# Cross attention: the row of subtracted maxima reaches the score banks by copies instead of a matmul

### Which function is being tuned?

```python
def attention(x, cond, wq, wk, wv, wo, bo):        # B=8, Sq=256, 16 heads of 64
    q, k, v = x @ wq, cond @ wk, cond @ wv         # split into heads
    attn = softmax(einsum('bqhd,bkhd->bhqk', q, k) * 64 ** -0.5)
    return einsum('bhqk,bkhd->bqhd', attn, v) @ wo + bo

h = layernorm(x, g1, b1); x = attention(h, h, ...) + x
h = layernorm(x, g2, b2); x = attention(h, ctx_768, ...) + x
h = layernorm(x, g3, b3)
a, gate = split(h @ w_ff1 + b_ff1)
out = (a * gelu(gate)) @ w_ff2 + b_ff2 + x
```

### What was edited?

For pairs 2 to 63 of the cross attention the matmul with the ones is left out. After the four row transfers SyncE issues two more: one copies the row of 512 values onto partitions 0 to 15 of a buffer, the other copies these onto partitions 16 to 127. The buffers are two tiles that the self attention used and the cross attention doesn't. Copies from the buffer into the three score banks then give the start value: the first by VectorE at tile step 9 of the pair before, ahead of its low part, the second and third by ScalarE at steps 9 and 10, after its exponentials. Each waits for the exponentials that free the bank and for the buffer; TensorE waits for the copy and adds the scores. Pairs 0 and 1 keep the matmul.

```diff
--- before.py
+++ after.py
@@ -206,6 +206,12 @@
         dk_hi = flat(raw[:, 1:3]).bitcast(F32R)
         dk_lo = flat(w1[:])
 
+        mb = [t.rearrange("p a q c -> p (a q c)").bitcast(F32) for t in (zn_hi, zn_lo)]
+        FAN = 8
+        PLAIN = 2
+        SEED_BY = ('dve', 'act', 'act')
+        SEED_STEP = {0: 9, 1: 10, 2: 11}
+
         CT_A = 11
         ct32 = wt.rearrange("p a c d -> p (a c d)")[0:DC, SKP:SKP + CT_A * P]
         ct32_end = sb("ct32_end", [DC, (CT - CT_A) * P])
@@ -244,6 +250,9 @@
             sem(n) for n in ("wr_ready", "wr_done", "wk_done", "diff_done", "d_ready", "dhi_done", "dlo_done",
                              "kap_ready", "kap_done", "qr_ready", "qr_done"))
         c32_done, c32_diff = sem("c32_done"), sem("c32_diff")
+        seeded = [sem(f"seeded{t}") for t in range(NSB)]
+        mb_in = [sem(f"mb_in{k}") for k in range(2)]
+        mb_first = [sem(f"mb_first{k}") for k in range(2)]
         kap_in = [sem(f"kap_in{n}") for n in range(2)]
         d_in = [sem(f"d_in{n}") for n in range(4)]
         end_in = sem("end_in")
@@ -536,6 +545,20 @@
                     sp.dma_start(x_stat[i][DC:P, KAP_IN[n]].bitcast(F32),
                                  kap[QROWS * i:QROWS * i + QROWS, KAP_IN[n]].bitcast(F32)).then_inc(kap_in[n], 16)
 
+            def spread_row(pr):
+
+                sp.wait_ge(s["mrow_in"][pr.hp % st.nq], (pr.g // st.nq + 1) * 64)
+                dst, first = mb[pr.g % 2], P // FAN
+                src = ct_hi[AUG:AUG + 1, pr.bs % 2, m_row(pr)].bitcast(F32).rearrange("p (o c) -> p o c", o=1).to_broadcast([1, first, W])
+                sp.dma_start(dst[0:first], src).then_inc(mb_first[pr.g % 2], 16)
+
+            def spread_rest(pr):
+
+                dst, first = mb[pr.g % 2], P // FAN
+                sp.wait_ge(mb_first[pr.g % 2], 16 * (pr.g // 2))
+                src = dst[0:first].rearrange("p (o c) -> p o c", o=1).to_broadcast([first, FAN - 1, W])
+                sp.dma_start(dst[first:P], src).then_inc(mb_in[pr.g % 2], 16)
+
             def d_rows(b, n, parts=(x_old, x_new)):
 
                 sp.wait_ge(dhi_done, 4 * b + n + 1)
@@ -558,10 +581,16 @@
                     new = pr.hp == NP_ - 1 and not last
                     if after and pr.g > 0:
                         row(after)
+                    spread = after and after.g >= PLAIN
                     if new:
                         load_end(sp, pr.b + 1, (pr.bs + 1) % 2)
+                    if spread:
+                        spread_row(after)
+                    if new:
                         d_rows(pr.b + 1, 0)
                         d_rows(pr.b + 1, 1)
+                    if spread:
+                        spread_rest(after)
                     if after:
                         kap_rows(after, 0)
                     if after and pr.g == 0:
@@ -819,6 +848,12 @@
                 act.wait_ge(d_ready, b * 4 + n + 1)
                 copy(dk_hi[0:DC, dcols(n)], bank[0:DC, 0:dwidth(n)]).then_inc(dhi_done, 1)
 
+            def seed_scores(pr, t):
+
+                act.wait_ge(mb_in[pr.g % 2], 16 * (pr.g // 2))
+                act.wait_ge(S["cross"]["exp_done"], pr.g * CT + t - NSB + 1)
+                copy(s_ps[CROSS.bank(pr.g, t)][:], mb[pr.g % 2]).then_inc(seeded[t], 1)
+
             def kap_copy(pr, n, bank):
 
                 act.wait_ge(kap_ready, 4 * pr.g + n + 1)
@@ -889,6 +924,11 @@
                         ahead = tile_ahead(st, pr, t, LEAD_ACT, last)
                         if ahead:
                             exponentials(*ahead)
+                        after = pr.next(1, last)
+                        if st is CROSS and after and after.g >= PLAIN:
+                            n = t + LEAD_ACT + NSB - CT
+                            if n >= 0 and n < NSB and SEED_BY[n] == "act":
+                                seed_scores(after, n)
                         for what, arg in steps[t]:
                             if what == "z":
                                 z_parts(st, pr.b + 1, (pr.bs + 1) % 2, z_bank[st])
@@ -977,6 +1017,12 @@
                 v.tensor_tensor(out=dk_lo[0:DC, dcols(n)], in0=bank[0:DC, 0:dwidth(n)],
                                 in1=dk_hi[0:DC, dcols(n)].bitcast(F32), op=ALU.subtract).then_inc(dlo_done, 1)
 
+            def seed_scores(pr, t):
+
+                dve.wait_ge(mb_in[pr.g % 2], 16 * (pr.g // 2))
+                dve.wait_ge(S["cross"]["exp_done"], pr.g * CT + t - NSB + 1)
+                v.tensor_copy(s_ps[CROSS.bank(pr.g, t)][:], mb[pr.g % 2]).then_inc(seeded[t], 1)
+
             def context_copy(n, b, bank):
 
                 dve.wait_ge(S["cross"]["chi_done"], b * 4 + n + 1)
@@ -1176,6 +1222,11 @@
                     steps, nxt = plan(st, pr, last)
                     for t in range(st.nt):
                         ahead = tile_ahead(st, pr, t, LEAD_DVE, last)
+                        after = pr.next(1, last)
+                        if st is CROSS and after and after.g >= PLAIN:
+                            for n in range(NSB):
+                                if t == SEED_STEP[n] and SEED_BY[n] == "dve":
+                                    seed_scores(after, n)
                         if ahead:
                             low_part(*ahead)
                         for what, arg in steps[t]:
@@ -1604,15 +1655,17 @@
                         for n in range(4):
                             if t == DGROUPS[n][0]:
                                 pe.wait_ge(d_in[n], 16 * D_DMAS * (pr.b + 1))
-                    if t < NSB:
-
+                    if t < NSB and pr.g < PLAIN:
                         mm(dst[:], ones0[:], ct_hi[:, kp, m_row(pr)], start=True, stop=False)
+                    if t < NSB and pr.g >= PLAIN:
+
+                        pe.wait_ge(seeded[t], pr.g - PLAIN + 1)
 
                     for part, q in enumerate((q_hi, q_lo)):
                         for hh in range(PAIR):
                             h = slice(hh * SQ, hh * SQ + SQ)
                             ins = mm(dst[:, h], x_stat[2 * hh + part][:, c], q[:, k, h], start=False, stop=(part, hh) == (1, 1),
-                                     skip_group_check=t >= NSB)
+                                     skip_group_check=t >= NSB or pr.g >= PLAIN)
                     ins.then_inc(s["scores_ready"], 1)
 
                 def values(pr, t):
```

### Where does the old version spend its time?

The page is one execution under the profiler, slowest core; times in us unless marked ns, Lnnn a source line. Parts: engine busy times, 40 slices in busy tenths (PEclk is TensorE's granted clock), DMA queues, the critical chain, the costliest instruction groups (busy, mean ns, idle before and its releaser), DMA issues.

```text
span 1789.8 us, 32265 instructions
## 1 busy us (share of the span) xinstructions
PE 1768.4 (99%) x10746; PEld 1532.0 (86%) x10746; DVE 1453.7 (81%) x2907; ACT 1448.2 (81%) x3164; POOL 441.0 (25%) x487
## 2 busy tenths in 40 slices
PE   8999999999999999999999999999999999999999
PEld 7888888878888888888888888888888888888877
DVE  6777777778888888888888888888888888888864
ACT  4778888868888887888888888888888888888883
POOL 1343333312230241024102421241223022301001
PEclk9999999999999999999999999999999999999999
DMA  5000010221123213212421141114111411131110
GB/s 131 1 2 2 9 34 2 39 52 40 39 70 86 45 40 86 66 41 47 100 52 40 39 112 40 39 42 120 40 40 43 116 40 40 40 98 39 40 39 24
DMA packets 137250, 90.16 MB, mean 50 GB/s; under 512 B 100160, under 2 KB 113344, under 8 KB 137088
## 3 DMA queue, kind: packets, MB, share of 16 engines
q1 hardware_dynamic: 136672, 87.98, 22.1%
q10 hardware_dynamic: 416, 0.13, 0.0%
HBM read 11.08 MB, written 1.05 MB: 7 GB/s over the span
## 4 chain that ended last, share of the span: by engine, by line
PE 92%; DMA 2%; SPq 2%; DVE 1%; ACT 1%; issue 1%; POOL 0%; ACTq 0%; DVEq 0%; POOLq 0%
PE bank L1614 21%; PE bank L1640 11%; PE bank L1643 11%; PE bank L1641 11%; PE bank L1578 10%; PE bank L1534 6%; PE bank L1609 3%; PE bank L1367 3%; PE bank L1574 2%; PE bank L1555 2%; PE bank L1557 2%; PE bank L1556 2%; PE bank L1595 2%; DMA x_new<-wt 2%; PE bank L1596 1%; PE bank L1597 1%
## 5 line engine op out<-in xcount | busy, mean ns | idle before, releaser
L1172 DVE TENSOR_TENSOR p_lo<-p,p_hi 128x512 fp32r<-128x512 f32 (+1 forms) x960 | 688.6, 718 | 11.1 <-ACT p_hi L881 10.3
L1153 DVE TENSOR_REDUCE mxp<-bank 128x1 f32<-128x400 f32 (+1 forms) x1024 | 560.6, 569 | 143.1 <-PE bank L1578 132.1
L880 ACT ACTIVATE p<-bank 128x512 f32<-128x512 f32 x960 | 587.9, 612 | 16.9 <-PE bank L1614 14.3
L881 ACT ACTIVATE p_hi<-bank 128x512 fp32r<-128x512 f32 x960 | 596.3, 621 | 0.0
L1578 PE MATMUL bank<-ct_hi,q_hi 96*128 96x400 f32 (+1 forms) x1024 | 320.0, 353 | 2.7 <-DVE mxp L1153 2.6
L745 POOL TENSOR_TENSOR o_sum<-o_sb,o_sum 128x256 f32<-128x256 f32 x112 | 89.3, 798 | 942.2 <-ACT o_sb L847 942.2
L1640 PE MATMUL bank<-p_hi,cn_hi 128*97 128x512 f32 x768 | 312.1, 406 | 0.4 <-ACT u_sb L796 0.4
L1643 PE MATMUL bank<-p_lo,cn_hi 128*97 128x512 f32 x768 | 302.8, 394 | 0.2 <-DVE p_lo L1172 0.2
L1641 PE MATMUL bank<-p_hi,cn_lo 128*97 128x512 f32 x768 | 301.7, 393 | 0.0
L1614 PE MATMUL bank<-q_lo,a_both 128*128 128x256 f32 x832 | 234.0, 281 | 0.0
L1614 PE MATMUL bank<-q_hi,x_new 128*128 128x256 f32 x832 | 233.8, 281 | 0.0
(11 more groups left out here) (153 smaller groups left out, 2830.2 us busy)
## 6 DMA issues: line engine op xcount, KB each, us to landing
x_new<-wt SPq DMA_DIRECT2D x128, 112.0 KB, 2.2
a_both<-wt SPq DMA_DIRECT2D x128, 112.0 KB, 2.2
x_new<-wt SPq DMA_DIRECT2D x128, 96.0 KB, 2.1
a_both<-wt SPq DMA_DIRECT2D x128, 96.0 KB, 2.1
x_new<-raw SPq DMA_DIRECT2D x16, 384.0 KB, 5.2
a_both<-raw SPq DMA_DIRECT2D x16, 384.0 KB, 4.5
craw<-in_ctx SPq DMA_DIRECT2D x8, 576.0 KB
q_hi<-negm SPq DMA_DIRECT2D x256, 0.5 KB, 2.0
```

The lines of the kernel that those rows point to most:

```text
L880: nc.scalar.activation(p_32[0:kr, k, :], s_ps[bank][0:kr, :], ACT.Exp, scale=SCALE)
L881: nc.scalar.activation(p_hi[0:kr, k, :], s_ps[bank][0:kr, :], ACT.Exp, scale=SCALE).then_inc(s["exp_done"], 1)
L1153: v.tensor_reduce(mxp[:, k, n // 4, n % 4:n % 4 + 1], mx[n % len(mx)][:, 0:MXW[n % 4]], AX.X, ALU.max).then_inc(s["mx_read"], 1)
L1172: v.tensor_tensor(out=p_lo[0:kr, k, :], in0=p_32[0:kr, k, :], in1=p_hi[0:kr, k, :].bitcast(F32), op=ALU.subtract).then_inc(s["plo_done"], 1)
```

### What were the times without the change?

| | |
|---|---|
| median of 3 runs | 1791.03 us (1790.49 to 1791.81) |
| profiled execution, its own time | 1791.98 us, span 1789.8 us |
| TensorE busy | 1768.4 us, 99% of the span, 10746 matmuls |
| VectorE busy | 1453.7 us, 81% |
| ScalarE busy | 1448.2 us, 81% |
| chain that ended last | PE 92%; DMA 2%; SPq 2%; DVE 1%; ACT 1% |
| granted TensorE clock | full in every slice |

### Faster or slower?

Run time went down by 0.72%.

The changed kernel takes 1778.91 us (median of 4 runs, 1776.24 to 1780.27) against 1791.0 us; the ratio is 0.9928, with a 95% interval of 0.9913 to 0.9943. That is faster by 0.7%, or some 13 us, where 39 us were forecast; the time lies outside the range. The profiled execution took 1778.62 us, with a span of 1776.7 us.

What follows compares the result with a forecast made beforehand. TensorE was taken to bound the cross attention. From 1791 us, 43 us for the removed matmuls came off and 4 us at batch changes and the x_new wait were given back: 1752 us, range 1746 to 1767 us.

Steps and rivals of the forecast that it cites:

- The worth of the matmul: In the cross attention, 186 matmuls removed at 0.23 us to the next start each: 43 us, all on the path.
- 4 us given back at the batch changes: At seven batch changes, sharing the queue with transfers taking 5.6 us to land, and in the x_new wait: some 4 us lost.
- the wait for x_new: TensorE's wait, 5.6 us already before the change; with the seven batch changes, some 4 us were to be given back.
- the new transfers land in time for the copies: The two transfers should land some microseconds before VectorE's step 9, except at the seven batch changes.
- called the copies free: Per pair, ScalarE comes to about 19.8 us and VectorE to 19.9 us of 21.3 us; TensorE still bounds.
- a window of 22 us for a pair: In the cross attention a pair takes about 22 us, all of it TensorE busy at the full clock.
- The strongest rival: Spread late in every pair: 0.9 us lost against 0.69 us won in 62 pairs, 1804 us; slower by over 0.2%: 0.04.

### Why was the prediction wrong?

**The main cause.** The change gained 13 us instead of 39 us. The matmul that went was worth 43 us, as predicted, but the two spread transfers cost 18 us, where 4 us were allowed, and the three copies cost 12 us, where nothing was allowed: 43 - 18 - 12 = 13. The larger loss arises because the transfers fall, seven times, into a stretch where the 16 transfer engines are full already. Where a batch changes, their share was 1.03 and 1.09 in two slices of 2 us before the change. Behind the spread transfers in SyncE's queue stand the kappa rows, 32 rows of the stationary operand of the scores that each pair needs anew. They now land 18.2 us into the pair instead of 16.7 us, and TensorE, which needs them for its first scores some 17 us into the pair, stands 1.5 to 2.4 us at every change (13.4 us in seven waits; before, two such waits over 0.3 us, of 0.8 and 0.5 us). With neither transfers nor copies at the seven changes, and the ones matmul kept there, the kernel took 1762.6 us; with the transfers alone put back there, read by nobody, 1781.5 us. That is 19 us for 14 transfers that together carry 1.8 MB.

**The worth of the matmul was right.** 186 times 0.23 us, the distance between two starts, gives 43 us. With the matmul left out and nothing in its place the kernel took 1747.3 us, a ratio of 0.9761, which is 43 us.

**The mis-sized term: 4 us given back at the batch changes.** The prediction saw the place, the seven changes and the wait for x_new, and put 4 us on it. The transfers cost 18 us: with all copies but transfers for two pairs only it took 1758.9 us, a ratio of 0.9826 against 0.9928. The step that failed was to ask only whether the new transfers land in time for the copies, and to size the delay of the kappa rows without working it out. The new transfers stand in front of transfers with less slack than themselves. That could be read before: TensorE already waited now and then for the kappa rows (5.6 us in seven waits between 400 and 1700 us, two of them at a change), so little slack was left there. Nor was any time counted for issuing: at one change the issue of the large transfer took 1.34 us and that of the next two, of kappa rows, 3.33 us, against 1.22 us before.

**A term that was missing: the half clock.** TensorE's granted clock is 0.50, which is 1.2 GHz, in some stretches of 3.4 us. The profile after has three in the attention; that of before has none. A stretch costs half its length, 1.7 us: with the transfers alone at the changes the four pairs with such a stretch lasted 25.0 to 25.8 us and the three without 23.6 to 23.7 us. Of the three stretches after, one stands at a wait of 2.4 us at a batch change, one at a wait of 1.7 us for kappa rows within a batch, and one early, 1.7 us behind a wait of 0.9 us that the kernel before has too, at the full clock. So one alone of this trace is plainly the transfers' doing. All runs together show more: the mean granted clock was 0.994 to 0.997 in the four runs of the change and 0.998 to 1.000 in those with the copies and next to no transfers. An estimate from the means of the two (0.9955 and 0.9993, times a span of 1770 us) is some 7 us of the transfers' 18 us. Waits of up to 2.4 us also stayed without a stretch. The Trainium skill ("TensorE: Matmul & The Clock Gate", section "What's actually happening") says that the slow clock is the default and activity releases it; by that, idle time brings it back, and the trace agrees: all but the first of the seven stretches in these two kernels begin between 0.4 us before and 1.6 us behind the end of a wait of 1.7 us or more.

**A term that was missing: the copies.** The prediction compared sums, 19.9 us of work in a pair of 21.3 us, and called the copies free. With the copies but next to no transfers the kernel took 11.6 us more than with neither (1758.9 against 1747.3 us), 0.19 us a pair. ScalarE's busy time from 420 to 1700 us rose from 1112.9 to 1170.9 us between those two. A sum over the pair hides one place where ScalarE already set the time: 2.5 us into the pair it writes `q_hi`, and TensorE's next matmul for the maxima waits for it. In all 22 ordinary pairs of the kernel before (pairs 1, 2 and 4 of a batch) that matmul's weight load began 0.05 us behind the end of `q_hi`, which leaves no slack:

```profile
1088.72 0.61 ACT L796 ACTIVATE q_hi<-bank 128x512 fp32r<-128x512 f32 x1
...
1089.38 0.19 PEld L1578 LDWEIGHTS bank<-ct_hi,q_hi 96*128 96x128 f32 x1
```

With the copies `q_hi` ended 2.61 us into the pair instead of 2.49 us (medians), and the matmul followed it by the same 0.05 us. That is 0.12 us of the 0.19 us; 0.07 us more arises at the first scores of the next pair, and what holds those up wasn't separated. ScalarE makes two of the three copies at the end of the pair before; no run leaves out one of the three alone.

**What was right in the ordinary pairs.** The transfers do little harm there: the pairs (1, 2 and 4 of a batch) shrank from 21.20 to 20.61 us, 0.59 us of the 0.69 us, and with the copies alone they were no shorter. The prediction took a window of 22 us for a pair; that changes nothing in its sum.

**The strongest rival** was that the buffer lands late in every pair. It lands late at the changes only, where VectorE and ScalarE waited for it (9.0 us and 6.0 us in seven waits each). That is not needed for the loss: with the transfers issued and their buffer unread, the seven pairs were longer still, 24.6 us on average against 22.8 us (0.7 us of it is the ones matmul that they keep, and four of the seven have a stretch at the half clock where the change in full has one). It isn't free either: the first pair of a new batch took 21.2 us in the changed kernel and 20.7 us with the copies and no transfers, some 3 us in seven pairs.

**Left open.** How the two transfers share the 19 us. With the small one alone (32 KB, sent ahead of the 1.5 MB of the new context) the kernel took 1772.6 us, so it carries about half, with runs from 1768.7 to 1778.0 us. It moved the context transfers back by 0.8 us, and the kappa rows came behind them; whether that is all of it isn't shown. With the large one issued by ScalarE instead of SyncE, at the same seven places, it took 1776.5 us, and SyncE's issue of the kappa rows was as slow as ever (4.6 us for the four). The Trainium skill ("DMA: Bandwidth & Descriptors", section "Issuing engines are not separate DMA queues") says that transfers run on the same 16 engines whoever starts them, and that another issuer saves only the time to issue. The trace agrees on that point, but ScalarE's own wait of 1.62 us in that kernel, and TensorE's 4.2 us of waits for ScalarE, keep its total from being a proof. No run has an order in which the kappa rows go first.

### What carries over to other kernels?

Before a transfer is added, look at the slice where the transfer engines are fullest, not at their mean (0.25 here, against slices of 1.03 and 1.09), and ask what stands behind it: here the cost fell on the transfer with the least slack, not on the new one. Before an instruction is given to an engine with idle time, look for the place where another engine already starts as soon as this one ends (0.05 us behind it here): the mean idle time says nothing of that place. When a once-per-batch stretch is full, leave the old way in place for that one step: with the ones matmul kept at seven of 62 places this change reaches a ratio of 0.9844 instead of 0.9928, 28 us instead of 13 us. A wait of 2 us on a TensorE that is otherwise dense may be charged again by the clock, as 1.7 us for each stretch here.

### What did the runs show of the hardware?

- A transfer's issue on SyncE isn't a fixed 0.6 us: at the batch changes, with the transfer engines full, two of them took 3.0 to 3.5 us instead of 1.2 us, and 3.15 us when the traffic ahead came from ScalarE's queue.
- A transfer of 224 KB within SBUF, from 16 partitions onto 112, took 3.9 us to land in ordinary pairs (median) and 6.0 to 6.5 us at the batch changes; one of 32 KB from one partition onto 16 took 2.7 us (median).
- The half clock came as stretches of 3.4 us around waits as short as 1.7 us in a TensorE that was busy 98% of the time, and not at each of them; one stretch stood 1.7 us behind a wait of 0.9 us.
- A copy of 128x512 float32 from SBUF into PSUM took 0.68 us on VectorE and 0.60 us on ScalarE.
